# Second layer of a two-layer AdaLN network: query units interleaved with value units, all queries evacuated by ScalarE

## The edit

In every round but the last one, the value and query units are put into one mixed order. The output blocks stand behind value unit 2 and query units 0, 2 and 4; each query unit comes behind the block that has read the heads which it overwrites. ScalarE evacuates all four pieces of each query unit and VectorE none. ScalarE's copy of the output product moves ahead of its query unit 6, and the transposes that need it move behind value unit 6. VectorE's residual moves behind value unit 7, and its normalisation of a later input behind value unit 5.

```diff
@@ -798,7 +798,7 @@
     NB = len(BATCHES)
     W = DH + 1
     LAST = PAIRS - 1
-    WO_AFTER = (2, 3, 5, 6)
+    WO_AFTER = (("v", 2), ("q", 0), ("q", 2), ("q", 4))
     WO_BLOCK = HEADS // len(WO_AFTER)
 
 
@@ -821,8 +821,8 @@
                 seq += [("k", u) for u in range(keys, upto)]
                 keys = upto
         if loop or g < LAST:
-            seq += [("v", u) for u in range(UNITS)]
-            seq += [("q", u) for u in range(UNITS)]
+            seq += [("v", 0), ("v", 1), ("v", 2), ("v", 3), ("q", 0), ("q", 1), ("v", 4), ("q", 2), ("q", 3), ("v", 5), ("q", 4),
+                    ("q", 5), ("v", 6), ("q", 6), ("v", 7), ("q", 7)]
             if loop or g + 2 <= LAST:
                 seq.append(("k", UNITS - 1))
             if loop or g + 3 <= LAST:
@@ -833,7 +833,7 @@
     assert ROUND == len(places(-1)) and ROUND % 3 == 0
     LOOP = PAIRS - 4
     EVERY = ("att", "ks", "turn", "k0", "v", "q", "k")
-    BY = {"act": ("att", "ks", "q"), "dve": ("att", "turn", "k0", "v", "k", "q"), "pe": EVERY}
+    BY = {"act": ("att", "ks", "q"), "dve": ("att", "turn", "k0", "v", "k"), "pe": EVERY}
 
     def count(by, g, n):
 
@@ -1036,9 +1036,8 @@
                 def queries(g, n, u):
                     unit_ready(act, g, n)
                     for par, ab, ps in pieces(g, n):
-                        if par == 0:
-                            last = act.activation(qa[half(ab), :, heads_of(u, par), :].rearrange("p t c s -> p c t s"), ps,
-                                                  ACT.Relu, scale=SCALE)
+                        last = act.activation(qa[half(ab), :, heads_of(u, par), :].rearrange("p t c s -> p c t s"), ps,
+                                              ACT.Relu, scale=SCALE)
                     evac["act"].mark(last)
 
                 def key_sums(g, n):
@@ -1072,7 +1071,7 @@
                             if isinstance(g, int) and g < 0:
                                 key_column(g)
                         elif w == "q":
-                            if u == 0 and (not isinstance(g, int) or g >= 0):
+                            if u == 6 and (not isinstance(g, int) or g >= 0):
                                 copy_output(g)
                             queries(g, n, u)
                         elif w == "turn":
@@ -1138,7 +1137,7 @@
                     if k == 0:
 
                         wait_evacuated(pe, "act", g - 1, at(g - 1, "q", UNITS - 1))
-                        wait_evacuated(pe, "dve", g - 1, at(g - 1, "q", UNITS - 1))
+                        wait_evacuated(pe, "dve", g - 1, at(g - 1, "v", UNITS - 1))
                         ks_col_done.wait(pe, g + 1)
                     acquire(g, n)
                     settle(pe, pe_settled)
@@ -1183,13 +1182,13 @@
                         else:
                             project(g, n, w, u, odd)
                         if not isinstance(g, int) or g >= 0:
-                            if w == "v" and u in WO_AFTER:
-                                output(g, WO_AFTER.index(u))
+                            if (w, u) in WO_AFTER:
+                                output(g, WO_AFTER.index((w, u)))
                             if isinstance(g, int) and g == LAST and (w, u) == ("att", NB - 1):
                                 for k in range(len(WO_AFTER)):
                                     output(g, k)
                                 turn_back(g)
-                            if (w, u) == ("q", 0):
+                            if (w, u) == ("v", 6):
                                 turn_back(g)
 
                 body(-1, 1)
@@ -1258,15 +1257,6 @@
                         last = dve.tensor_tensor(v[half(ab), :, heads_of(u, par), :].rearrange("p t c s -> p c t s"), ps, scale, ALU.mult)
                     evac["dve"].mark(last)
 
-                def queries(g, n, u):
-
-                    unit_ready(dve, g, n)
-                    for par, ab, ps in pieces(g, n):
-                        if par == 1:
-                            last = dve.tensor_scalar(qa[half(ab), :, heads_of(u, par), :].rearrange("p t c s -> p c t s"), ps,
-                                                     0.0, SCALE, ALU.max, ALU.mult)
-                    evac["dve"].mark(last)
-
                 def attend(g, n, k):
 
                     t0, m = batch(k)
@@ -1296,14 +1286,12 @@
                 def body(g, odd):
                     link.start(steps_of(-1) + (sum(steps_of(r) for r in range(g)) if isinstance(g, int) else g * steps_of(g))
                                if not isinstance(g, int) or g >= 0 else 0)
-                    after = None if isinstance(g, int) and g < 0 else ("q", 2) if has(g, 1) else places(g)[-1]
+                    after = None if isinstance(g, int) and g < 0 else ("v", 7) if has(g, 1) else places(g)[-1]
                     for n, (w, u) in plan(g):
                         if w == "att":
                             attend(g, n, u)
                         elif w == "v":
                             values(g, n, u)
-                        elif w == "q":
-                            queries(g, n, u)
                         elif w in ("k", "k0"):
                             keys(g, n, u, pair_of(w, u, g, odd))
                         elif w == "turn":
@@ -1315,7 +1303,7 @@
                             residual(g)
                         if has(g, 3) and (w, u) == ("v", 3):
                             measure(g + 3)
-                        if has(g, 3) and (w, u) == ("v", 6):
+                        if has(g, 3) and (w, u) == ("v", 5):
                             normalise(g + 3)
                     assert link.n == steps_of(g), (link.n, steps_of(g))
```

## The computation

```python
def _L1_attn_ref(x, Wq, Wk, Wv, Wo, bo):
    HEADS, DIM_HEAD = 64, 64
    SCALE = DIM_HEAD ** (-0.5)
    b, s, dim = x.shape
    q = (x @ Wq).reshape(b, s, h, dh)
    k = (x @ Wk).reshape(b, s, h, dh)
    v = (x @ Wv).reshape(b, s, h, dh)
    q = jax.nn.relu(q) * SCALE
    k = jax.nn.relu(k)
    kv = jnp.einsum('bsid,bsjd->bsdj', k, v)
    out = jnp.einsum('bsid,bsdj->bsij', q, kv)
    q_norm = jnp.einsum('bsid,bsd->bsi', q, k.sum(axis=2))
    out = out / (q_norm[..., None] + EPS)
    out = out.reshape(b, s, h * h)
    return out @ Wo + bo
```

## The kernel as it stood

| what | before |
|---|---|
| time, median of 3 runs (lowest to highest) | 3389.1 us (3387.45 to 3391.65) |
| profiled execution: its own time; span of its trace | 3384.91 us; 3382.9 us |
| TensorE matmul busy | 2865.3 us (85%) |
| VectorE busy | 2806.6 us (83%) |
| ScalarE busy | 1058.4 us (31%) |
| GpSimd busy | 880.5 us (26%) |
| mean granted TensorE clock | 0.934 of full speed |
| L1258, VectorE evacuating values, one piece | 690 ns, 1024 times |
| L1266, VectorE evacuating queries, one piece | 695 ns, 512 times |
| L1040, ScalarE evacuating queries, one piece | 626 ns, 512 times |

### Its profile

One profiled execution on the slowest core, in us unless ns is written; L12 is line 12 of the kernel. 1 busy time (PEld: TensorE's weight loads), 2 busy tenths in 40 slices (PEclk: granted clock), 3 DMA queues, 4 the chain that ended last, 5 costly groups with the idle time before them and its releaser, 6 DMA issues. The chain is left out here.

```text
span 3382.9 us, 96254 instructions
## 1 busy us (share of the span) xinstructions
PE 2865.3 (85%) x37618; PEld 2469.8 (73%) x37618; DVE 2806.6 (83%) x5724; ACT 1058.4 (31%) x2488; POOL 880.5 (26%) x920
## 2 busy tenths in 40 slices
PE   4767676379999999999999999999999985888876
PEld 2334333279989998998899899899989985788632
DVE  5999999688888888888888888888888883777589
ACT  2333333112233233223222322322232242545354
POOL 3655555301112111111111121111112111222166
PEclk8888888689999999999999999999999997988899
DMA  2000000200000000000000000000000002111033
GB/s 56 23 25 23 26 23 26 66 12 7 7 12 7 8 8 11 8 7 12 8 7 7 12 7 7 11 8 8 7 12 7 5 9 77 41 39 37 32 101 88
DMA packets 104408, 76.08 MB, mean 22 GB/s; under 512 B 8384, under 2 KB 101312, under 8 KB 103872
## 3 DMA queue, kind: packets, MB, share of 16 engines
q1 hardware_dynamic: 104000, 70.19, 7.2%
HBM read 48.21 MB, written 21.95 MB: 21 GB/s over the span
## 5 line engine op out<-in xcount | busy, mean ns | idle before, releaser
L1118 PE MATMUL l_ring<-l_hT_hi,l_w_hi 128*128 128x256 f32 x3072 | 906.5, 295 | 35.8 <-DVE l_qa L1266 20.9
L1119 PE MATMUL l_ring<-l_hT_lo,l_w_hi 128*128 128x256 f32 x3072 | 861.0, 280 | 0.0
L1120 PE MATMUL l_ring<-l_hT_hi,l_w_lo 128*128 128x256 f32 x3072 | 860.7, 280 | 0.0
L1258 DVE TENSOR_TENSOR l_v<-l_ring,l_ks 64x512 f32<-64x512 f32 x1024 | 706.1, 690 | 133.3 <-PE l_ring L1120 118.6
L1009 POOL TENSOR_TENSOR l_qa<-l_qa,l_rden 128x384 f32<-128x384 f32 (+1 forms) x320 | 282.7, 885 | 1418.6 <-DVE l_rden L1279 1129.2
L1118 PEld LDWEIGHTS l_ring<-l_hT_hi,l_w_hi 128*128 128x128 f32 x3072 | 579.5, 189 | 79.4 <-DVE l_qa L1266 24.5
L1119 PEld LDWEIGHTS l_ring<-l_hT_lo,l_w_hi 128*128 128x128 f32 x3072 | 580.8, 189 | 0.3
L1120 PEld LDWEIGHTS l_ring<-l_hT_hi,l_w_lo 128*128 128x128 f32 x3072 | 579.8, 189 | 0.0
L1163 PE MATMUL l_o_ps<-l_qa,l_wo 64*128 64x128 f32 x8192 | 491.3, 272 | 2.1 <-DVE l_qa L1281 2.1
L1163 PEld LDWEIGHTS l_o_ps<-l_qa,l_wo 64*128 64x128 f32 x8192 | 467.4, 185 | 18.8 <-issue 2.2
L1149 PE MATMUL l_ring<-l_v,l_qa 64*64 64x65 f32 x16384 | 315.8, 229 | 80.8 <-issue 45.6
(11 more groups left out here) (214 smaller groups left out, 3665.4 us busy)
## 6 DMA issues: line engine op xcount, KB each, us to landing
l_staged<-L_wqkv SPq DMA_DIRECT2D x32, 192.0 KB, 2.4
l_x<-x SPq DMA_DIRECT2D x64, 64.0 KB
x<-l_y SPq DMA_DIRECT2D x64, 64.0 KB
l_h<-x SPq DMA_DIRECT2D x64, 64.0 KB
l_xres<-x SPq DMA_DIRECT2D x64, 64.0 KB
l_wo<-L_wo SPq DMA_DIRECT2D x2, 2048.0 KB, 18.8
x<-l_xres SPq DMA_DIRECT2D x64, 64.0 KB
fa_x<-x SPq DMA_DIRECT2D x64, 64.0 KB
```

What stands on the lines that cost most here:

```text
L1118: pe.matmul(ps[:, c], w_hi[:, cols], hi, start=True, stop=False)
L1119: pe.matmul(ps[:, c], w_hi[:, cols], lo, start=False, stop=False)
L1120: last = pe.matmul(ps[:, c], w_lo[:, cols], hi, start=False, stop=True)
L1258: last = dve.tensor_tensor(v[half(ab), :, heads_of(u, par), :].rearrange("p t c s -> p c t s"), ps, scale, ALU.mult)
```

## On the chip

About level: a run takes 0.31% more time than it did.

The changed kernel takes 3399.37 us (median of 11 runs, 3395.94 to 3405.45) beside 3389.23 us before (median of 11 runs, 3383.91 to 3393.23): the ratio is 1.0031, with a 95% interval of 1.0022 to 1.0041. The forecast had the sign right and was almost three times too large: +28 us against +10 us.

A forecast was written before the change was run, and what follows sets the result against it. TensorE was taken to bound the second layer's attention; new waits of 1.75 + 1.0 us less 1.84 us removed gave +0.9 us a round, +28 us over 31 rounds: 3417 us, 3376 to 3440 us in 8 of 10 cases, slower 0.71.

The forecast's parts named there:

- a new wait of 1.75 us at the transposes: Behind query unit 5, ScalarE's copy comes too late for TensorE one value unit later: new wait of about 1.75 us a round.
- taking VectorE off the queries removes a wait of 0.67 us within the query units: In the query units, TensorE's 0.67 us wait for a buffer that VectorE frees late goes.
- ahead of the first attend, 1.17 us of waiting for VectorE becomes about 1.0 us of waiting for ScalarE: Before the first attend, the 1.17 us wait for VectorE's last query pieces goes; ScalarE's query unit 7 costs about 1.0 us.
- elsewhere in the mixed order each buffer is free in time: In the rest of the mixed order, no new waits for buffers, since an output block lies between most units.
- the first attend is the end of the round: At the round's end, TensorE's waits were summed only up to the first attend, giving +0.9 us a round.
- The way to the other side: At the transposes, a wait under half the sum lets removed waits win 0.5 us or more a round: about 3372 us; faster 0.18.

## Looking back

### Why the prediction had the right sign and the wrong size

**The main cause of the outcome.** The changed kernel makes ScalarE's copy of the output product behind its evacuation of query unit 5, 2.50 us long, while TensorE wants the copy one value unit (1.42 us) later. TensorE therefore stands still for 1.57 us in each of the 31 rounds that have queries, and all that stands behind it in its order comes later by that; in the trace of the changed kernel these waits add up to 49.2 us. With the copy placed one query unit earlier, and nothing else changed, the kernel took 3352 us instead of 3399 us (0.9884 of the kernel before on its chip, against 1.0031); with TensorE's transposes placed one value and one query unit later instead, it took 3350 us (0.9887). So this one wait costs about 47 to 50 us, and without it the change would have been a gain of 1.1% to 1.2%.

**Step: a new wait of 1.75 us at the transposes, from 2.55 us of queries, 0.37 us of copy and 0.3 us of hand-over less 1.42 us of work.** Right. The trace shows 1.57 us of idle time, and the stretch from the first output block to the transposes of the later input shortened by 1.79 us (37.82 to 36.03 us) when the copy was moved earlier.

**Step: taking VectorE off the queries removes a wait of 0.67 us within the query units.** Right in kind, too small. The forecast took the idle time that the profile prints, which counts from the modelled end of a pipelined matmul (0.28 us behind its start, where the next one starts after 0.12 us). From start to start, the first matmul behind the wait came 0.94 us after the last one ahead of it, where 0.12 us is the rule: a loss of 0.82 us; and with the new wait taken out, the same stretch is 0.93 us shorter than before (36.96 to 36.03 us). That is 0.26 us a round more than forecast, about 8 us over 31 rounds. With the transposes moved later it is 35.92 us, so 0.1 us of this split is open.

**Step: ahead of the first attend, 1.17 us of waiting for VectorE becomes about 1.0 us of waiting for ScalarE.** The size is right: 0.92 us in the round looked at, and the first attend came 0.20 us sooner behind the transposes of the later input (1.55 to 1.35 us). In every second round the loop's branch lies there, 4.14 us before and 4.08 us after, and the gain is 0.06 us. But this wait does not end the round, as the next step shows.

**Step: elsewhere in the mixed order each buffer is free in time.** Right: between 1000 and 2700 us of the changed kernel's trace no projection waits for the evacuation of a query or value unit.

**Step: the first attend is the end of the round.** The forecast counted TensorE's waits up to there and put everything behind it at nothing. This is the step that failed outright. Two attends later TensorE needs the key sums, and these wait for VectorE's chain of key unit, sums and low part. Before, VectorE could start that chain only 0.22 us ahead of the first attend, behind its last query piece; now it starts 0.58 us ahead of it. The distance from the first attend to the key sums fell from 2.76 to 2.41 us. The forecast had no term for it. It is worth 0.35 us in a round with no branch ahead and less behind a branch, where the clock varies; about 0.3 us on the whole (from the first attend to the next output block 26.20 us before and 25.91 us after, means over 25 rounds), some 9 us in 31 rounds. That VectorE's chain sets the end is seen from the transposes of the later input to the key sums: 4.31 us before, 3.76 us in the changed kernel, and 3.76 us too with the copy earlier or the transposes later, where the first attend itself came 0.1 to 0.2 us later.

**The sum.** Forecast per round: +1.75 + 1.0 - 0.67 - 1.17 = +0.91 us. Measured from start to start: +1.79 - 0.93 - 0.13 (mean of 0.20 and 0.06) - 0.3 = +0.43 us, and 30 rounds of the profiled executions took 12.6 us longer, 0.42 us a round. So the difference between +28 and +10 us lies in two terms: the wait in the query units, sized at 0.67 us where 0.93 us went, and VectorE's chain to the key sums, put at nothing where about 0.3 us went. The split of the gains is read from the traces; only the new wait was tested by runs.

**The two halves of the change need each other.** The new order with VectorE still on half of the queries took 3440 us: VectorE then holds up the first attend by 2.1 us. ScalarE on all queries in the old order took 3568 us: eight query units in a row keep ScalarE busy for 20.2 us, where TensorE needs 1.42 us a unit. In the changed kernel value and query units are mixed, with output blocks between, and neither engine's evacuation holds up a projection. The two kernels with half of the change also paid with the clock, which fell to 0.50 at the first attend in nearly every round (last section).

**The way to the other side** was named in the forecast: a copy that comes early enough to leave under half of the wait, for 0.5 us or more a round and 3372 us. That figure does not come out of the forecast's own terms: with half of 1.75 us left they give 0.88 + 1.0 - 1.84 = +0.04 us a round, with none of it left -0.84 us, some 3363 us. The kernel with the copy one query unit earlier took 3352 us beside 3386 us before, -1.1 us a round. By the traces it lies below 3363 us because the wait in the query units and VectorE's chain were worth more than forecast.

### What to carry to other kernels

When work is moved to an idle engine, look for the short job on that engine which another engine waits for: here 0.37 us of copying behind 2.50 us of evacuation turned a gain of 1.1% into a loss of 0.3%, with the engine idle for 2.90 us ahead of the two. Put such a job directly behind its producer, or let its consumer ask for it later. Size a wait from the starts of the instructions around it rather than from the idle time printed for a pipelined engine, and follow a round's end past its first wait to the last one that the next round has.

### What the runs showed of the hardware

TensorE's granted clock held through the short waits of the changed kernel, but fell at most of the loop's ends, and in two of the other kernels at nearly every first attend. Windows of the kernel before around two loop branches (us, busy time of PE, PEld, DVE, ACT and POOL, granted clock, DMA share, GB/s):

```profile
1271.20:1275.00 3.80, 0.33 (x3) 0.09 (x1) 3.69 (x6) 0.61 (x1) 0.00 (x0) 1.00 0.15 44
1275.00:1277.30 2.30, 1.67 (x91) 1.59 (x92) 0.42 (x1) 0.71 (x2) 0.00 (x0) 1.00 0.05 11
...
1799.60:1803.30 3.70, 0.18 (x2) 0.00 (x0) 3.59 (x6) 0.61 (x1) 0.00 (x0) 0.86 0.15 43
1803.30:1807.10 3.80, 3.66 (x112) 3.42 (x112) 1.03 (x4) 0.73 (x2) 0.12 (x1) 0.50 0.04 9
...
1809.20:1811.50 2.30, 2.30 (x20) 2.17 (x19) 1.23 (x1) 0.00 (x0) 0.00 (x0) 1.00 0.00 0
```

After 3.7 us with hardly any matmul the clock stood at 0.50, the lower level of 1.2 GHz, and the same 112 matmuls of the first attends took 3.81 us instead of 2.26 us. At the other loop end, with as little work, it stayed at 1.00; it fell at 10 of the 12 loop ends between 1000 and 2700 us. The changed kernel behind its 1.57 us wait, and then the kernel with ScalarE alone on the queries in the old order, where TensorE waits about 0.83 us in every unit and then 2.25 us ahead of the first attend:

```profile
1872.20:1875.00 2.80, 2.75 (x23) 2.75 (x24) 1.30 (x2) 0.85 (x2) 0.00 (x0) 1.00 0.00 0
```

```profile
1955.00:1960.00 5.00, 3.33 (x26) 2.92 (x26) 0.00 (x0) 4.88 (x9) 0.00 (x0) 1.00 0.09 26
1960.00:1965.00 5.00, 3.29 (x26) 2.89 (x26) 0.00 (x0) 4.88 (x9) 0.00 (x0) 1.00 0.00 0
1967.20:1970.00 2.80, 0.47 (x6) 0.27 (x7) 1.71 (x3) 2.72 (x6) 0.00 (x0) 1.00 0.08 23
...
1971.10:1974.50 3.40, 3.40 (x63) 3.10 (x55) 2.07 (x6) 1.97 (x6) 1.89 (x2) 0.50 0.02 5
1974.50:1977.00 2.50, 2.50 (x29) 2.37 (x31) 1.23 (x1) 0.00 (x0) 0.00 (x0) 1.00 0.03 7
```

Behind 1.57 us it stayed at 1.00, and so it did through the waits of 0.83 us; behind these and the 2.25 us together it fell to 0.50 for 3.4 us. In that kernel this came at all 24 first attends between 1000 and 2700 us, with the loop's branch or without, and with the new order alone, where the first attend waits 2.1 us, at 24 of 25. So the times of these two kernels hold a cost of the clock beside that of the waits; no run separates the two.

The loop's branch costs TensorE 2.6 us in every second round of the kernel before: 4.14 us against 1.55 us from the transposes to the first attend. In all kernels run here the stretch with the branch lies within 0.14 us of 4.14 us, though without it the stretch goes from 1.35 to 2.68 us: what the first attend waits for is hidden behind the branch. The Trainium skill, "Runtime: NRT & Kernel Launch", section "Instruction fetch mechanics", says that a taken branch to a target outside the instruction pages at hand makes the engine fetch that page before it goes on. The stop is in keeping with that; no run here separated the fetch from the rest of the loop's end.

ScalarE's query piece of 64 x 512 took 621 ns on average and VectorE's value piece of the same size 689 ns. The Trainium skill, "VectorE: DVE Perf Modes", section "The TRN2 errata — SBUF-src ops pay a fixed extra latency per instruction", gives 172 + 512 cycles at 1.2 GHz and 120 + 512 cycles at 0.96 GHz for such reads from PSUM, by estimate 570 and 658 ns; the measured times lie 9% and 5% above. The same section's formula for an fp32 tensor_tensor, 512 + 151 cycles at 0.96 GHz, gives 691 ns by estimate, and VectorE's 689 ns agree with that one.
